# A Mamba block and FFN on one core: state scans merged in pairs by channel halves, the skip on TensorE, and a new order

**Profile.** One profiled execution on the slowest core, in us unless ns is written; L12 is line 12 of the kernel. 1 busy time (PEld: TensorE's weight loads), 2 busy tenths in 40 slices (PEclk: granted clock), 3 DMA queues, 4 the chain that ended last, 5 costly groups with the idle time before them and its releaser, 6 DMA issues. The chain is left out here.

```text
span 1313.2 us, 18840 instructions
## 1 busy us (share of the span) xinstructions
PE 1060.7 (81%) x4673; PEld 674.9 (51%) x4673; DVE 1127.8 (86%) x1722; ACT 1125.8 (86%) x1497; POOL 944.7 (72%) x855
## 2 busy tenths in 40 slices
PE   0374789898888989898888989888888989886875
PEld 0143456465545546465655546564555646564633
DVE  0389999999999999999999999999999999999620
ACT  2676798999898999999899898989899899987765
POOL 4275868878777778878777878877777878867322
PEclk9776899999999999999999999999999999997988
DMA  3233433334343443334333433433333333433100
GB/s 132 74 126 133 139 137 121 122 121 145 100 130 116 135 137 129 123 121 143 104 126 108 145 123 122 129 130 110 120 123 127 128 128 118 137 132 105 43 0 18
DMA packets 66323, 152.95 MB, mean 116 GB/s; under 512 B 6896, under 2 KB 32176, under 8 KB 65968
## 3 DMA queue, kind: packets, MB, share of 16 engines
q1 hardware_dynamic: 64496, 148.89, 33.7%
q10 hardware_dynamic: 1728, 3.04, 0.6%
HBM read 146.67 MB, written 5.24 MB: 116 GB/s over the span
## 5 line engine op out<-in xcount | busy, mean ns | idle before, releaser
L799 DVE TENSOR_TENSOR_SCAN ring<-ring,state 128x512 f32<-128x512 f32 x512 | 622.4, 1222 | 38.3 <-ACT ring L331 37.4
L632 POOL TENSOR_TENSOR state<-du,b_wide 128x1024 f32<-128x1024 f32 x256 | 600.9, 2368 | 30.4 <-DVE du L885 10.5
L331 ACT ACTIVATE ring<-delta,a_neg 128x512 f32<-128x512 f32 x512 | 345.2, 685 | 71.1 <-DVE state L812 64.4
L812 DVE TENSOR_TENSOR state<-ring,c_wide 128x512 f32<-128x512 f32 x512 | 343.3, 679 | 3.6 <-issue 0.7
L1020 PE MATMUL y<-ident,state 128*128 128x128 f32 x2048 | 268.3, 283 | 18.3 <-DVE state L812 18.3
L1020 PEld LDWEIGHTS y<-ident,state 128*128 128x128 f32 x2048 | 243.3, 146 | 73.3 <-DVE state L812 38.6
L1035 PE MATMUL work<-hid_a,h 128*128 128x512 f32 x512 | 236.6, 612 | 37.9 <-ACT delta L449 36.4
L320 ACT ACT_TABLE_LOAD x149 | 191.2, 1283 | 19.4 <-DMA skip<-in_skip 16.8
L740 POOL TENSOR_TENSOR hid_b_lo<-whole,hid_b_hi 128x512 fp32r<-128x512 f32 x64 | 94.5, 1486 | 121.4 <-ACT hid_b_hi L520 104.3
L1035 PEld LDWEIGHTS work<-hid_a,h 128*128 128x128 f32 x512 | 96.8, 196 | 155.7 <-issue 153.6
L1110 PE MATMUL work<-xn_t,w_conv 128*128 128x512 f32 x256 | 116.7, 599 | 0.0
(11 more groups left out here) (101 smaller groups left out, 1478.1 us busy)
## 6 DMA issues: line engine op xcount, KB each, us to landing
b_wide<-bc_rows SPq DMA_DIRECT2D x128, 512.0 KB, 3.9
c_wide<-bc_rows SPq DMA_DIRECT2D x128, 512.0 KB, 3.7
x_in<-in_x SPq DMA_DIRECT2D x16, 256.0 KB, 4.2
x_res<-in_x SPq DMA_DIRECT2D x16, 256.0 KB, 3.0
out<-out_t SPq DMA_DIRECT2D x16, 256.0 KB, 3.5
state<-in_h ACTq DMA_DIRECT2D x1, 1024.0 KB, 5.6
h<-in_h ACTq DMA_DIRECT2D x1, 1024.0 KB, 10.4
bc_rows<-dbl SPq DMA_DIRECT2D x16, 64.0 KB, 1.6
```

The lines of the kernel that those rows point to most:

```text
L331: nc.scalar.activation(ring[q % RING][:, :], delta[:, s.slot(ahead), c, :], ACT.Exp, scale=a_neg[:, c, n:n + 1]).then_inc(decay_ready, 1)
L632: nc.gpsimd.tensor_tensor(state[:, n % H_SLOTS, :, :], du[:, s.slot(ahead), :, :], b_wide[:, g % B_SLOTS, k:k + 1, :].to_broadcast([P, DC, ...
L799: nc.vector.tensor_tensor_scan(ring[q % RING][:, :], ring[q % RING][:, :], state[:, n % H_SLOTS, c, :], 0.0, ALU.mult, ALU.add).then_inc(s ...
L812: nc.vector.tensor_tensor(state[:, n % H_SLOTS, c, :], ring[q % RING][:, :], c_wide[:, g % B_SLOTS, k, :], ALU.mult).then_inc(prod_ready, 1)
```

**Timings so far.**

- time, median of 3 runs: 1318.68 us (1312.5 to 1319.32)
- the profiled execution: 1314.98 us, span 1313.2 us
- VectorE (DVE) busy: 1127.8 us, 86%
- ScalarE (ACT) busy: 1125.8 us, 86%
- TensorE (PE) busy: 1060.7 us, 81%
- GpSimd (POOL) busy: 944.7 us, 72%
- moved by DMA: 152.95 MB, mean 116 GB/s

**Reference program.**

```python
xn = _layernorm(x, norm_w, norm_b)
x_ssm, z = split(xn @ W_in)                    # 256 channels each
x_conv = silu(conv4(x_ssm) + conv_b)           # 4 taps along the sequence
dt_low, B_mat, C_mat = split(x_conv @ W_x, [64, 80])
delta = softplus(dt_low @ W_dt + b_dt)
A = -exp(A_log)                                # 256 x 16
# over t:  h = exp(delta*A) * h + delta * B * u ;  y = sum_n h * C
y = selective_scan(x_conv, delta, A, B_mat, C_mat) + x_conv * D
out = residual + (y * silu(z)) @ W_out

h = silu(x @ w1 * s1) * (x @ w2 * s2)          # 128 -> 512
h = gelu(h @ h1 * hs1)                         # exact gelu, 512 -> 512
h = gelu(h @ h2 * hs2)
out = h @ w3 * s3                              # 512 -> 128
```

**Patch.**

- A unit is now a pair of states of one channel half, 128x1024, instead of one state of one half. The two decays are written side by side into a PSUM tile of two banks, in a ring of two such tiles. One scan and one product run over the pair. The first half of the channels goes through all its states, then the second.
- So that one scan can run over two rows, the decay at position 0 of each row has to be 0: after delta*u is formed, `cut_decays` sets delta there to 1e18, and A is held at or under -1e-15.
- One PSUM bank, y, serves both halves in turn, and the gate of the first half is in the middle of the step.
- The rows of C are loaded once for each half (16 loads of 512 KB a sequence, 8 before) into two slots. The rows of B are loaded once, into eight slots, ahead of their sequence.
- The skip x_conv*D no longer goes through ScalarE and transposes. TensorE multiplies x_conv by a diagonal matrix of D into y. x_conv gets two buffers.
- The rounded copy of the first gelu is a Copy of the whole one, not a second Gelu from PSUM.
- The softplus works in du and sp_u; sp_abs goes.
- The lists of all engines are in a new order, the work banks are dealt out anew, and the last stage lies two steps behind instead of three. GpSimd and TensorE prepare the norm of sequence i+2 at the end of a step.

```diff
@@ -24,14 +24,16 @@
 
 LOG_BIAS = 1.0 - 2.0 ** -23
 
-H_SLOTS = 8
+H_SLOTS = 6
 B_GROUP = 2
-B_SLOTS = 2
-B_GROUPS = NS // B_GROUP
-CHUNKS = NS * DC
-RING = 3
+C_SLOTS = 2
+PAIRS = NS // B_GROUP
+UNITS = PAIRS * DC
+RING = 2
+
+BIG, LEAST_RATE = 1e18, -1e-15
 ROOT_STEPS = {"pre": 8, "o1": 4, "x2": 3, "fin": 4}
-AHEAD, BEHIND, LOOP_FROM, LOOP_TO = 2, 3, 6, 14
+AHEAD, BEHIND, LOOP_FROM, LOOP_TO = 2, 2, 4, 14
 
...
-def ring_wait(b, q):
-
-    if q >= RING:
-        return b * CHUNKS + q - RING + 1
-    return (b - 1) * CHUNKS + max(r for r in range(CHUNKS) if r % RING == q) + 1
+def slot_wait(b, k):
+
+    if k >= H_SLOTS:
+        return b * UNITS + k - H_SLOTS + 1
...
-        y_ps = [ctx.enter_context(nc.psum_tensor(f"y{c}", [P, TT, P], F32)) for c in range(DC)]
-        ring = [ctx.enter_context(nc.psum_tensor(f"ring{k}", [P, SEQ], F32)) for k in range(RING)]
+        y_ps = ctx.enter_context(nc.psum_tensor("y", [P, TT, P], F32))
+        ring = [ctx.enter_context(nc.psum_tensor(f"ring{k}", [P, B_GROUP, SEQ], F32)) for k in range(RING)]
         work = [ctx.enter_context(nc.psum_tensor(f"work{k}", [P, SEQ], F32)) for k in range(3)]
-        NORMED, DBL, PROJECT, ROWS, LAST, RESULT = 1, 2, 0, 2, 2, 1
-        CONV, GATE, DELTA, GATED = (1, 2), (0, 0), (0, 1), (0, 2)
-        FIRST, FIRST2 = (2, 0, 2, 0), (2, 0, 1, 2)
-        SECOND, THIRD = (0, 2, 0, 1), (0, 2, 1, 2)
+        NORMED, DBL, PROJECT, ROWS, LAST, RESULT = 0, 0, 2, 0, 2, 2
+        CONV, GATE, DELTA, GATED = (0, 1), (1, 1), (0, 2), (0, 2)
+        FIRST, FIRST2 = (0, 1, 1, 0), (0, 2, 2, 0)
+        SECOND, THIRD = (1, 0, 1, 2), (2, 0, 1, 2)
 
...
+            def c_groups(s, ahead, units):
+
+                if not s.has(ahead):
+                    return
+                b = s.i + ahead
+                for k in units:
+                    if k == 0:
                         sp.wait_ge(rows_stored, (b + 1) * 16)
                         stand(sp, sp_passed)
-                    wait(sp, prod_ready, b * CHUNKS + (g - B_SLOTS + 1) * B_GROUP * DC)
+                    wait(sp, prod_ready, b * UNITS + k - C_SLOTS + 1)
                     stand(sp, sp_passed)
+                    g = k % PAIRS
                     rows = bc_rows[s.slot(ahead), 1, g * B_GROUP:(g + 1) * B_GROUP, :]
-                    sp.dma_start(c_wide[:, g % B_SLOTS, :, :], rows.partition_broadcast(P)).then_inc(c_loaded[g % B_SLOTS], 16)
+                    sp.dma_start(c_wide[:, k % C_SLOTS, :, :], rows.partition_broadcast(P)).then_inc(c_loaded[k % C_SLOTS], 16)
...
                 for q in chunks:
-                    n, c = divmod(q, DC)
+                    k, j = divmod(q, B_GROUP)
+                    c, n = k // PAIRS, k % PAIRS * B_GROUP + j
                     act.wait_ge(delta_ready, b + 1)
-                    wait(act, prod_ready, ring_wait(b, q))
-                    nc.scalar.activation(ring[q % RING][:, :], delta[:, s.slot(ahead), c, :], ACT.Exp,
+                    wait(act, prod_ready, b * UNITS + k - RING + 1)
+                    nc.scalar.activation(ring[k % RING][:, j, :], delta[:, s.slot(ahead), c, :], ACT.Exp,
                                          scale=a_neg[:, c, n:n + 1]).then_inc(decay_ready, 1)
 
...
-            def skips(s, ahead, chunks):
-
-                if not s.has(ahead):
-                    return
-                b = s.i + ahead
-                for c in chunks:
-                    act.wait_ge(xconv_ready, b * DC + c + 1)
-                    wait(act, skip_added, b)
-                    nc.scalar.activation(skip_p[:, c, :], x_conv[:, c, :], ACT.Copy,
-                                         scale=skip[:, c:c + 1]).then_inc(skip_ready, 1)
...
                     wait(act, l3_ready, b * HC)
-                    nc.scalar.activation(hid_b_hi[:, o, :], work[SECOND[o]][:, :], ACT.Gelu,
-                                         scale=hs1[:, o:o + 1]).then_inc(g1hi_ready, 1)
+                    nc.scalar.activation(hid_b_hi[:, o, :], whole[:, o % 2, :], ACT.Copy).then_inc(g1hi_ready, 1)
...
                     act.wait_ge(late_loaded, LATE)
-                decays(s, 0, range(0, 3))
-                second_gelus(s, -2, range(0, 3))
                 exp_table()
+                decays(s, -1, [30, 31])
+                decays(s, 0, [0, 1])
+                second_gelus(s, -2, [2, 3])
+                exp_table()
+                decays(s, 0, [2])
+                gated_rows(s, -1, [0])
                 decays(s, 0, [3])
-                gated_rows(s, -1, [0])
-                decays(s, 0, [4])
                 gated_rows(s, -1, [1])
-                decays(s, 0, [5])
-                normed_rows(s, 1)
-                decays(s, 0, [6, 7])
-                second_gelus(s, -2, [3])
+                decays(s, 0, [4, 5])
                 z_silus(s, 1, [0])
                 exp_table()
+                decays(s, 0, [6, 7])
+                o1_normed(s, -1)
                 decays(s, 0, [8, 9])
-                o1_normed(s, -1)
-                decays(s, 0, [10])
-                result(s, -2)
-                decays(s, 0, [11, 12])
-                z_silus(s, 1, [1])
                 x_conv_silus(s, 1, [0, 1])
                 exp_table()
-                decays(s, 0, [13])
+                decays(s, 0, [10, 11])
+                result(s, -2)
                 copy_x_dbl(s, 1)
+                upper_rows(s, -1)
+                decays(s, 0, [12, 13])
+                z_silus(s, 1, [1])
+                gates(s, -1, [0])
+                finish(s, -2)
+                gates(s, -1, [1])
+                exp_table()
                 decays(s, 0, [14])
-                upper_rows(s, -1)
+                softplus_abs(s, 1, [0])
                 decays(s, 0, [15])
-                gates(s, -1, [0, 1])
-                exp_table()
-                decays(s, 0, [16])
-                softplus_abs(s, 1, [0])
-                decays(s, 0, [17])
                 softplus_relu(s, 1, [0])
-                decays(s, 0, [18])
-                finish(s, -2)
-                decays(s, 0, [19])
                 gates(s, -1, [2, 3])
                 exp_table()
-                decays(s, 0, [20])
+                decays(s, 0, [16, 17])
                 softplus_abs(s, 1, [1])
-                decays(s, 0, [21])
+                decays(s, 0, [18])
                 softplus_exp(s, 1)
-                decays(s, 0, [22])
+                decays(s, 0, [19])
                 softplus_log(s, 1)
-                decays(s, 0, [23])
+                decays(s, 0, [20, 21])
+                softplus_tail(s, 1)
                 first_gelus(s, -1, [0])
+                softplus_relu(s, 1, [1])
                 first_gelus_upper(s, -1, [0])
+                first_gelus(s, -1, [1])
                 exp_table()
-                decays(s, 0, range(24, 27))
-                softplus_tail(s, 1)
-                exp_table()
-                decays(s, 0, [27])
-                softplus_relu(s, 1, [1])
-                decays(s, 0, [28, 29])
-                first_gelus(s, -1, [1])
+                decays(s, 0, range(22, 25))
                 first_gelus_upper(s, -1, [1])
+                decays(s, 0, [25])
                 first_gelus(s, -1, [2])
                 first_gelus_upper(s, -1, [2])
                 first_gelus(s, -1, [3])
                 first_gelus_upper(s, -1, [3])
                 exp_table()
-                decays(s, 0, [30])
-                skips(s, 1, [0, 1])
-                decays(s, 0, [31])
+                decays(s, 0, [26, 27])
+                normed_rows(s, 2)
+                decays(s, 0, [28, 29])
+                second_gelus(s, -1, [0, 1])
...
+                    c, g = divmod(k, PAIRS)
                     pool.wait_ge(du_ready, b + 1)
-                    pool.wait_ge(b_loaded[g % B_SLOTS], (b * (B_GROUPS // B_SLOTS) + g // B_SLOTS + 1) * 16)
-                    wait(pool, y_added, b * NS + n - H_SLOTS + 1)
-                    nc.gpsimd.tensor_tensor(state[:, n % H_SLOTS, :, :], du[:, s.slot(ahead), :, :],
-                                            b_wide[:, g % B_SLOTS, k:k + 1, :].to_broadcast([P, DC, SEQ]),
-                                            ALU.mult).then_inc(input_ready, 1)
+                    pool.wait_ge(b_loaded[g], (b + 1) * 16)
+                    wait(pool, y_added, slot_wait(b, k))
+                    nc.gpsimd.tensor_tensor(state[:, k % H_SLOTS, :, :],
+                                            du[:, s.slot(ahead), c:c + 1, :].to_broadcast([P, B_GROUP, SEQ]),
+                                            b_wide[:, g, :, :], ALU.mult).then_inc(input_ready, 1)
...
-                inputs(s, 0, [0, 1])
-                both_norms(s, 1)
-                inputs(s, 0, [2, 3])
-                add_x2(s, -3)
-                inputs(s, 0, [4, 5])
+                inputs(s, 0, range(0, 5))
+                outer_norm(s, 1)
                 root(s, -1, "o1", o1n_ready)
-                inputs(s, 0, [6])
+                inputs(s, 0, [5])
```

(221 more changed lines are left out.)

139 lines of the change are left out of this document (39 added, 100 removed).

**Outcome.** New time over old: 0.993, so faster.

The changed kernel takes 1305.77 us (median of 20 runs, 1297.51 to 1313.78), against 1315.34 us for the kernel before (20 runs of its own beside them). The ratio is 0.993, with a 95% interval of 0.991 to 0.995: 0.7% faster, 9.6 us, where 57 us were forecast. Two of the ten runs of the kernel with GpSimd's norm moved, further down, fell in a slower state of the chip; they count in its median and not in its ratio.

A forecast was written before the change was run, and what follows sets the result against it. VectorE sets the pace before, ScalarE becomes the limit after: a step of 74.4 us falls 3.6 to 70.8, sixteen give 57 us, and 1318.7 - 57 = 1262 us, between 1235 and 1305.

The forecast's parts named there:

- merging two instructions into one: VectorE: 256 products fewer, about 37 us, and 256 scans fewer, about 37 more; some 75 us, 4.7 a sequence.
- The loads of C: 128 more loads, 3.7 us each to landing, about 5.8 us to hide it; in the slower case, chance 0.10.
- ScalarE would become the limit: ScalarE needs 66.8 us a sequence against VectorE's 65.5; at 94.3% busy the step is 70.8 us, 3.6 shorter.
- the skip copies: ScalarE loses these copies: 21.2 us, or 1.3 us a sequence.
- The ring of two pairs: A decay starts only after the product two units before; with other waits 5 us a step, about 1340 us, slower 0.10.
- The ends: Start and end of the pipeline stay about as they are, so 57 us comes straight off 1318.7.
- The count of table loads: On ScalarE, the table loads stay as many by the lists.
- the diagonal product on TensorE: Adds a little to TensorE's 64.7 us a sequence, below ScalarE's 66.8.

The follow-up runs named there:

- the first four experiments: Against the changed kernel: instructions split again, GpSimd's norm ahead of input 13, last C loads ahead of B, both orders; ratios to kernel before 0.989, 0.995, 0.974, 0.980.

**Why the prediction was wrong.**

The kernel was forecast to become 57 us faster, at 1262 us, and became 9.6 us faster (ratio 0.993). The direction was right, the size was not.

**The main cause: merging two instructions into one saved almost nothing.** The forecast took 146 ns as the fixed cost of each VectorE instruction, from the durations 679 ns at 512 elements and 1212 ns at 1024, and so 75 us for 512 instructions fewer. That step failed. The durations came out as forecast (2290 ns for a scan of 1024 and 1220 for a product, 75 us less in their sum), but VectorE's time did not follow them. A duration contains time that overlaps with the next instruction: the next start comes 0.59 us after a product of 0.68 and 1.13 us after a scan of 1.22. From start to start a merged scan saves 0.07 us and a merged product 0.04, at most 28 us in all (256 x 0.11). Of the 1.8 us a sequence, about half is paid back where a product directly follows its own scan and has to wait for its end, six times a sequence, 0.16 us in the mean. With the merged instructions issued again as halves, and nothing else changed, the kernel took 1297.8 us, against 1305.8 us merged (ratios 0.989 and 0.993 to the kernel before, with overlapping intervals). VectorE's own time (from start to start, without waits of over 0.15 us) was 70.2 us a sequence split and 70.0 merged, 0.2 us where 4.7 were forecast. It had been 70.6 in the kernel before, so all parts of the change together took 0.6 us off it. This is also how the Trainium skill draws an instruction, in "Perfetto Trace Analysis", section "DVE / Act Engine Instruction": the reported end is the acknowledgement of the last write, and the next instruction may prefetch before it. The trace agrees, with starts 0.09 us before the reported end of the instruction ahead.

**The loads of C were named as a risk and priced at nothing in the sum.** C was now loaded twice a sequence, into two slots. The forecast compared 3.7 us to landing with 5.8 us of work between two uses of a slot, and that holds. What was overlooked is the order of SyncE's list. The loads of C for the last two units stand behind loads of B that wait for GpSimd, and VectorE waited 21.5 us for C. With the last loads of C moved ahead of those of B the kernel took 1278.65 us, ratio 0.974 (0.970 to 0.978): about 25 us by the ratios, over twice the change's whole gain. The DMA share of 0.54 and some 183 GB/s stayed while the waits went, so the doubled traffic was not their cause. The gain is larger than the waits for C. Another part of it stands at the four turns of the loop in the full stretch, where VectorE's waits fell from 15.5 to 7.9 us; the rest was not separated.

**VectorE's own list grew in a place that the forecast did not look at.** The series of the softplus, one VectorE instruction a sequence with two inputs in SBUF, takes 2635 ns instead of 1208, because it now meets a GpSimd product: where the two met it ended 1.08 us after that product did. "SBUF — State Buffer" of the Trainium skill, section "Who interferes with whom", states it: a VectorE instruction with two SBUF inputs contends with a GpSimd instruction that reads SBUF, over a shared port pair that one of them holds exclusively. The trace agrees, in both directions: the four GpSimd norms next to it took 3.68 us, and 1.75 in the kernel before. But it set no time. With GpSimd's norm moved so that the series took 1.1 us a sequence less, the kernel stayed at 0.995 (0.991 to 0.999), and the waits of scans for ScalarE's decays rose from 7.8 to 23.5 us in 800.

**That ScalarE would become the limit was right only in part.** Its work fell as forecast from the skip copies (89.1% of a step of 74.8 us is 66.6 us, 66.8 forecast), but it never reached the 94.3% that the sum gave it, and VectorE stayed the busiest, at 93.0%. It did not set the pace alone either. Time taken off VectorE's instructions did come back as waits for decays: with both the C loads and GpSimd's norm moved, VectorE's own time was 68.6 us of a step of 73.1, and the kernel took 1283.0 us, no better than with 70.1 us and the C loads moved alone. So even a merge that had saved what was forecast might not have shortened the step as much; no run shows that. The ring of two pairs, named as the other risk, was not the cause: with split instructions and early C loads, releasing it by rows instead of pairs gave 1275.4 against 1276.4 us. What holds the step near 73 us, the order of the lists or TensorE behind them, was not settled.

**The ends were said to stay as they are.** The first scan starts 7.8 us earlier, and the first sequence is normed on ScalarE at 20.0 us instead of 30.1. In the two profiles the stretch from the first to the last scan is 1170.3 us before and 1175.0 after, so in them the start is the only part that became shorter. The profiled run of the changed kernel is 8.0 us over its median; if that surplus lies in the middle, the middle of a median run is some 3 us shorter than before, and the start is most of the 9.6 us. That is an estimate; no run undid the earlier start alone. The count of table loads stayed at 293 in the trace, as forecast, and the diagonal product on TensorE did no visible harm.

**What to carry to other kernels.**

Price a merge of instructions by the distance from start to start in the timeline, not by durations: busy times of neighbours overlap, and at 512 elements there is next to nothing left to save. Two independent halves need not be slower than one long instruction (1297.8 and 1305.8 us here), as the consumer of the first half need not wait for the second. In an in-order queue of loads, put a load that is needed soon ahead of one that waits for something late, however early that one's own deadline seems to lie.

**What the runs showed of the hardware.**

A VectorE product that directly follows the 1024-element scan it reads starts 2.32 to 2.43 us after it; an unrelated instruction starts after 2.19. Two scans of 512 in a row take 2.24 us to the next start, whether that is the product of the first or an unrelated instruction.

VectorE's first instruction after a turn of the loop came late in the changed kernel: it was idle for 3.3 to 4.6 us at four such places (487.7, 640.6, 789.0 and 941.0 us), where the kernel before shows at most 0.4. The profile puts two of the four waits (3.8 us each) down to nothing it shows, and the others to ScalarE and GpSimd. The steps that begin at 494.8 and 796.0 us, behind two of them, took 78.2 and 77.3 us. The granted clock of TensorE was at its lower level, 1.2 GHz, for 13.7 us in each of the two, from 493.7 and 794.0 us, around waits of TensorE for VectorE and ScalarE of 0.8 to 2.3 us. What makes the turn slow was not tried.

The mean granted clock of the profiled runs was 0.942 before, 0.925 in the changed kernel and 0.940 with the last loads of C moved. In all twenty runs of the changed kernel it was 0.919 to 0.934, and 0.935 to 0.951 in the thirteen of the kernel before that stood beside the first four experiments. A lower clock can be a result of the waits as well as a cause of time, and no run separates the two.
